# Moving three of eight bank products and some small sums from VectorE to ScalarE and GpSimd in a product-key feed-forward stage

## The edit

Banks 0, 2 and 4 of each tile are copied by ScalarE from PSUM to new SBUF buffers, which frees the PSUM half, and GpSimd multiplies them into `vals`; VectorE keeps banks 1, 3, 5, 6 and 7. GpSimd computes the candidate sums at the head of `decode`, and splits the experts' numbers into block and row (`divide`, four dependent operations instead of three). The waits follow.

```diff
+POOL_BANKS = (0, 2, 4)
+DVE_BANKS = (1, 3, 5, 6, 7)
+    weights = [sb(f"weights{x}", [P, CHUNK], F32) for x in range(len(POOL_BANKS))]
-    DECIDE, FOLD = 7, 3
+    DECIDE, FOLD, DIVIDE = 4, 3, 4
...
         def turn_choices(j):
             pe.wait_ge(deciding, DECIDE * (j + 1))
+            pe.wait_ge(dividing, DIVIDE * (j + 1))
...
-                pe.wait_ge(weighted, BANKS * i + k + 1)
+                if k - 2 in POOL_BANKS:
+                    pe.wait_ge(evicted, len(POOL_BANKS) * i + POOL_BANKS.index(k - 2) + 1)
+                elif k >= 2:
+                    pe.wait_ge(weighted, len(DVE_BANKS) * i + DVE_BANKS.index(k - 2) + 1)
...
         def up_product(i):
-            pe.wait_ge(weighted, 2 + BANKS * (i + 1))
+            pe.wait_ge(weighted, len(DVE_BANKS) * (i + 1))
+            pe.wait_ge(pool_weighted, len(POOL_BANKS) * (i + 2))
...
+        def evict(i, x):
+            act.wait_ge(weight_full, BANKS * i + POOL_BANKS[x] + 1)
+            act.wait_ge(pool_weighted, len(POOL_BANKS) * i + x + 1)
+            nc.scalar.copy(weights[x][:], weight_ps[:, POOL_BANKS[x] % 2, :]).then_inc(evicted, 1)
...
         def body(i, pair, par, ahead):          # ScalarE
+            evict(i, 0)
             if ahead >= 2:
                 copy_keys(i + 2)
+            evict(i, 1)
+            evict(i, 2)
             if ahead:
                 copy_choices(i + 1)
                 rectify(i + 1)
...
         def decode(j):                          # GpSimd
+            pool.wait_ge(topped, 2 * j + 1)
+            for a, b, o in candidates(tops[:, :, 0, :], tops[:, :, 1, :], cand):
+                last = nc.gpsimd.tensor_tensor(o, a, b, ALU.add)
+            last.then_inc(summed, 1)
...
+        def pool_weigh(i, x):
+            k = POOL_BANKS[x]
+            pool.wait_ge(rectified, 2 + BANKS * i + BANKS)
+            pool.wait_ge(evicted, len(POOL_BANKS) * i + x + 1)
+            v = vals[:].rearrange("p n (s t) -> p s n t", s=2)[:, :, :, BANK_PAIRS * k:BANK_PAIRS * (k + 1)]
+            nc.gpsimd.tensor_tensor(v, weights[x][:].rearrange("p (t s n) -> p s n t", s=2, n=BLOCKS), v, ALU.mult)\
+              .then_inc(pool_weighted, 1)
+
+        def divide(j):
+            n = DIVIDE * j
+            pool.wait_ge(deciding, DECIDE * (j + 1))
+            pool.wait_ge(choices_turned, j)
+            pool.sem_inc(passed, 1)
+            nc.gpsimd.tensor_scalar(choice[:, 1, :], expert[:], 1.0 / P, 0.5 - 0.5 / P, ALU.mult, ALU.subtract)\
+              .then_inc(dividing, 1)
+            pool.wait_ge(dividing, n + 1)
+            pool.sem_inc(passed, 1)
+            nc.gpsimd.tensor_scalar(choice[:, 1, :], choice[:, 1, :], FLOOR, FLOOR, ALU.add, ALU.subtract)\
+              .then_inc(dividing, 1)
+            pool.wait_ge(dividing, n + 2)
+            pool.sem_inc(passed, 1)
+            nc.gpsimd.tensor_scalar(choice[:, 0, :], choice[:, 1, :], -float(P), None, ALU.mult).then_inc(dividing, 1)
+            pool.wait_ge(dividing, n + 3)
+            nc.gpsimd.tensor_tensor(choice[:, 0, :], choice[:, 0, :], expert[:], ALU.add).then_inc(dividing, 1)
...
         def body(i, pair, par, ahead):          # GpSimd
             if ahead == 3:
                 copy_x(i + 3, 1 - par, True)
             if ahead >= 2:
                 decode(i + 2)
+            if ahead:
+                pool_weigh(i + 1, 0)
+                pool_weigh(i + 1, 1)
+                pool_weigh(i + 1, 2)
+            if ahead >= 2:
+                divide(i + 2)
...
-            for a, b, o in candidates(tops[:, :, 0, :], tops[:, :, 1, :], cand):
-                last = nc.vector.tensor_tensor(o, a, b, ALU.add)
-            last.then_inc(summed, 1)
...
             if step == 3:
+                dve.wait_ge(dividing, DIVIDE * j)
...
-            if step == 4:                       # and steps 5 and 6: the split, on VectorE
...
-            for k in range(BANKS):
+            for x, k in enumerate(DVE_BANKS):
                 if ahead >= 1:
                     weigh(i + 1, k)
-                if k == 1 and finish_before is not None:
+                if x == 0 and finish_before is not None:
                     finish(*finish_before)
-                if ahead >= 2 and k < DECIDE:
-                    decide(i + 2, k)
+                if ahead >= 2 and x < DECIDE:
+                    decide(i + 2, x)
```

## The computation

```python
q = (x @ Wq + bq).reshape(-1, N_HEADS, D_KEYS)          # 8 heads, 128 = 2 x 64
s1 = jnp.einsum('bhc,hnc->bhn', q[..., :64], keys[:, 0])  # 64 keys a side
s2 = jnp.einsum('bhc,hnc->bhn', q[..., 64:], keys[:, 1])
s1t, i1 = lax.top_k(s1, 8)
s2t, i2 = lax.top_k(s2, 8)
all_scores = (s1t[..., :, None] + s2t[..., None, :]).reshape(-1, 8, 64)
all_idx = (i1[..., :, None] * 64 + i2[..., None, :]).reshape(-1, 8, 64)
scores, best = lax.top_k(all_scores, 8)
indices = jnp.take_along_axis(all_idx, best, axis=-1)   # of 4096 experts
inner = jnp.einsum('bd,bhkd->bhk', x, w_down[indices])
vals = jax.nn.relu(inner) * jax.nn.softmax(scores, axis=-1)
out = jnp.einsum('bhk,bhkd->bd', vals, w_up[indices])
```

## The kernel as it stood

| what | value |
|---|---|
| time, median of 3 (lowest, highest) | 3752.89 us (3752.16, 3757.0) |
| the profiled execution: time, span | 3743.79 us, 3742.0 us |
| busy, share of the span | PE 83%, DVE 77%, ACT 38%, POOL 36% |
| feed-forward stage, 2600 to 3000 us: busy | PE 335.70, DVE 386.18, ACT 131.55, POOL 56.01 us |
| granted TensorE clock there | 0.94 |
| `weigh` (L1278, 128x512 f32), DVE | x512, mean 684 ns |
| `row_hot` (L1270), `sided` (L1263), DVE | x128 each, mean 2276 and 2286 ns |
| candidate sums (L1179), 2500 to 3500 us, DVE | 35 of 206 and 105 of 223 ns |
| splitting steps L1230, L1238, same stretch, DVE | mean 184 and 215 ns |
| weight loads (PEld L988) that follow idle time with no releaser shown, same stretch | 63.0 us, 42 times, longest 2.6 us |

### One profiled run, no edit

One profiled execution on the slowest core, in us unless ns is written; L12 is line 12 of the kernel. 1 busy time (PEld: TensorE's weight loads), 2 busy tenths in 40 slices (PEclk: granted clock), 3 DMA queues, 4 the chain that ended last, 5 costly groups with the idle time before them and its releaser, 6 DMA issues.

```text
span 3742.0 us, 79130 instructions
## 1 busy us (share of the span) xinstructions
PE 3087.6 (83%) x28105; PEld 2072.9 (55%) x28168; DVE 2885.2 (77%) x7872; ACT 1429.9 (38%) x2690; POOL 1330.4 (36%) x868
## 2 busy tenths in 40 slices
PE   6889888888888888888658888888888888888888
PEld 3334343343434334343247777777777777777777
DVE  3556656656665755666379999999999999999997
ACT  0444445444444544444323233233233333332332
POOL 0566646656565655656511111111111111111110
PEclk8999999999999999999879999999999999999999
DMA  2110111111011011011010000000000000000000
GB/s 55 36 36 22 34 35 31 25 37 35 19 38 36 21 35 36 24 31 36 20 36 3 2 2 3 2 2 2 3 2 2 3 2 2 2 3 2 2 3 4
DMA packets 60358, 67.84 MB, mean 18 GB/s; under 512 B 23090, under 2 KB 33231, under 8 KB 59999
## 3 DMA queue, kind: packets, MB, share of 16 engines
q1 hardware_dynamic: 60190, 65.56, 7.0%
HBM read 10.45 MB, written 4.19 MB: 4 GB/s over the span
## 4 chain that ended last, share of the span: by engine, by line
DVE 34%; issue 12%; PE 3%; DVEq 1%; ACT 0%; DMA 0%; SPq 0%; ACTq 0%
DVE ranks L1176 5%; DVE row_hot L1270 4%; DVE sided L1263 4%; DVE vals L1278 4%; DVE tops L1171 4%; DVE place L1189 2%; DVE block_hot L1251 2%; PE weight_ps L988 2%; DVE match L1194 1%; DVE best L1184 1%; DVE coded L1205 1%; DVE expert L1226 1%; DVE cand L1179 1%; DVE choice L1218 0%; PE up_ps L1000 0%
## 5 line engine op out<-in xcount | busy, mean ns | idle before, releaser
L663 DVE TENSOR_REDUCE maxima<-wide 128x1 f32<-128x768 f32 (+6 forms) x704 | 686.8, 1025 | 415.9 <-PE wide L389 413.9
L556 ACT ACTIVATE probs<-score 128x512 f32<-128x512 f32 (+3 forms) x1536 | 707.4, 490 | 697.0 <-PE score L416 370.0
L594 POOL TENSOR_TENSOR sums<-sums,probs 128x2048 f32<-128x2048 f32 (+3 forms) x256 | 776.1, 3032 | 118.1 <-ACT probs L556 94.7
L413 PE MATMUL score<-stack 98*128 98x512 f16 (+3 forms) x1536 | 506.8, 348 | 114.8 <-ACT probs L556 103.3
L988 PE MATMUL weight_ps<-sided,row_hot 128*128 128x64 f16 x8192 | 353.7, 203 | 288.1 <-DVE row_hot L1270 144.9
L1058 ACT ACTIVATE vals<-inner_ps 128x512 f32<-128x512 f32 x512 | 306.1, 598 | 669.4 <-PE inner_ps L975 669.4
L1102 POOL CAST ranksf<-ranks 128x128 f32<-128x128 uint32 x64 | 22.4, 350 | 1508.6 <-DVE ranks L1176 1508.6
L387 PE MATMUL wide<-stack 96*128 96x512 f16 (+3 forms) x1536 | 432.3, 357 | 127.1 <-DMA stack<-parts 96.9
L988 PEld LDWEIGHTS weight_ps<-sided,row_hot 128*128 128x128 f16 x8192 | 306.7, 104 | 370.1 <-DVE vals L1278 166.4
L975 PE MATMUL inner_ps<-xT,down 128*128 128x128 f32 x4096 | 479.5, 278 | 0.7 <-ACT vals L1058 0.7
L1000 PE MATMUL up_ps<-up,vals 128*128 128x128 f32 x4096 | 476.6, 278 | 0.0
(11 more groups left out here) (119 smaller groups left out, 3596.5 us busy)
## 6 DMA issues: line engine op xcount, KB each, us to landing
stack<-parts SPq DMA_DIRECT2D x768, 64.0 KB, 2.0
out_dram<-result SPq DMA_DIRECT2D x64, 64.0 KB, 1.5
down<-in_downT_dram SPq DMA_DIRECT2D x1, 2048.0 KB, 9.9
stack<-neg_parts SPq DMA_DIRECT2D x64, 8.0 KB, 1.8
x_next<-in_xT_dram SPq DMA_DIRECT2D x8, 116.0 KB
x_here<-in_xT_dram SPq DMA_DIRECT2D x8, 116.0 KB
peT<-in_peT_dram SPq DMA_DIRECT2D x1, 512.0 KB, 5.6
peb<-in_pe_dram SPq DMA_DIRECT2D x1, 512.0 KB, 6.7
```

The source lines that it names most:

```text
L413: mm = nc.tensor.matmul(e[:, 0:w], ks[0:EXACT + PARTS, h, P * kt:P * (kt + 1)], qs[0:EXACT + PARTS, h, q0:q0 + w], start=True, stop=not di ...
L556: nc.scalar.activation(probs[u % RING][:, h, 0:w], score[h % 2][:, 0:w], ACT.Exp)\
L594: nc.gpsimd.tensor_tensor(dst, dst, src, ALU.add).then_inc(pool_sums, 1)
L663: nc.vector.tensor_reduce(maxima[:, heads[0]:heads[0] + n, qt], src, AX_X, ALU.max)\
```

## Forecast, written ahead of the run

VectorE bounds the kernel before at 28.3 us a tile; after the change TensorE's loop takes 23.4 plus 4.9, again 28.3 us. Adding 0.35 us a tile for stalls, it predicted 3775 us, range 3680 to 3855.

## Measured

Slower: a run takes 4.6% more time than it did.

The changed kernel takes 3924.82 us (median; 3916.54 to 3929.29) against 3752.52 us beside it: a ratio of 1.0461, 95% interval 1.0432 to 1.0489. It is 172 us slower, 2.7 us for each of 64 tiles. The forecast had the direction, and with 3775 us one eighth of the size; the time lies 70 us above its range.

A forecast was written before the change was run, and what follows sets the result against it.

The forecast's parts named there:

- end of inner product to bank 2: TensorE's loop: bank 2 waits for ScalarE's copy behind table loads; 5.9 us every second tile, else 3.8, average 4.9.
- bank 2 to the transposes: TensorE's loop: expert reduction ends 5.5 us after bank 2, then GpSimd's split takes 2.3 us; 7.8 us together.
- the loop closes through TensorE, ScalarE and GpSimd: Feed-forward loop: work moved off VectorE enters TensorE's loop, 23.4 us from bank 2 plus 4.9 on average, 28.3 us.
- VectorE's saved 2.8 us a tile: VectorE loses three weighs (1.8 us), four candidate sums (0.6) and three small operations (0.4); this gain becomes waiting.
- a last term, 0.35 us a tile: TensorE stalls before weight loads, no releaser shown: VectorE's load hid part, the new loop will not; 0.35 us a tile added.
- the two products at full clock: TensorE after the split: choices' transposes 0.6 us, then up and inner product 15.0 us; 15.6 us together.
- whether GpSimd's multiplies fit before it: Between bank 2 and the expert reduction's end, some 5.5 us on: GpSimd's 512-element multiply, 1.27 us, fits before that.

## Looking back

### Why the direction was right and the size wrong

**The main cause, shown.** Moving three banks to ScalarE and GpSimd is what makes the change slow. With all eight banks on VectorE again, the sums and the split still on GpSimd, the kernel took 3687.05 us, 238 us less than the changed one and 64 us less than the kernel before. The move of the banks does two things to the chain that makes the next tile's choices: it stretches VectorE's small operations in that chain, and it takes away the weighs under which the rest of the chain was hidden. So TensorE stands idle for about 4 us in every tile ahead of the choices' transposes, and after that its clock is low for most of the up product. The first part alone does not explain it: with GpSimd's multiplies cut to an eighth the stretching was gone, and the hole was still 3.3 us.

TensorE's loop in three stretches, in us a tile, as means of all whole tiles from 2500 to 3500 us:

| stretch | forecast | before | changed | 16 products in the hole | multiplies cut to an eighth | all banks on VectorE |
|---|---|---|---|---|---|---|
| end of inner product to bank 2 | 4.9 | 5.8 | 4.5 | 4.5 | 4.6 | 4.8 |
| bank 2 to the transposes | 7.8 | 6.7 | 9.0 | 9.0 | 7.5 | 7.1 |
| transposes to end of inner product | 15.6 | 16.0 | 17.7 | 15.5 | 17.0 | 15.6 |
| whole loop (rounded by itself) | 28.3 | 28.5 | 31.2 | 29.0 | 29.0 | 27.4 |

**Right: the loop closes through TensorE, ScalarE and GpSimd.** The prediction said that VectorE's saved 2.8 us a tile would become waiting, since bank 2 waits for ScalarE's copy behind up to three table loads, and the transposes wait for GpSimd's split. From the end of the inner product to bank 2 it gave 5.9 and 3.8 us in alternate tiles; two tiles of the changed kernel show 5.9 (3002.19 to 3008.10) and 3.2 (3034.20 to 3037.44). VectorE's busy share of 2600 to 3000 us fell from 96.5% to 87%.

**Luck in the direction.** The forecast's loop came to 28.3 us, the same as its figure for the kernel before: by that sum alone nothing would change. It called for a slower kernel only by a last term, 0.35 us a tile for TensorE's stalls with no releaser before weight loads, and that term had no such stall to stand on: none longer than 0.3 us is left in the changed kernel except the wait of the transposes itself. The direction came true through two other steps, which the forecast had too short.

**The step that failed most: the two products at full clock.** The prediction took 0.6 us for the transposes and 15.0 us for the up and inner product, 15.6 us together, from a tile of the kernel before in which the clock was full. In the changed kernel the same row of work, from the start of the transposes to the end of the inner product, took 17.7 us on average: 2.1 us a tile more than forecast, and 1.7 more than in the kernel before, whose own mean was 16.0. The granted clock shows why: after the 4 us in which TensorE was idle it averaged 0.70 and 0.62 in two stretches of 5 us, a mixture of its two levels, 1.2 and 2.4 GHz, and was 1.00 afterwards. With 16 products of the identity in the hole, whose results nothing reads, and no wait removed, the granted clock was 1.00, the up product fell from the 8.46 and 9.01 us of two tiles to 7.31 us, and the time from 3924.8 to 3781.6 us. These 143 us (2.2 a tile) are not all of the change's making: the kernel before had a clock of 0.94 from 2600 to 3000 us (0.90 after the change) and lost part of them too. What the change added in this stretch is 1.7 us a tile, some 110 of the 172 us.

The Trainium skill, in TensorE: Matmul & The Clock Gate, section Part 1: The HAM clock gate, says that the throttled state is the default and activity releases it. By that rule, filling the wait gives the time back, and the run with filling agrees.

**The second step that failed: bank 2 to the transposes.** The prediction gave 7.8 us (5.5 to the end of the reduction of the experts' numbers, 2.3 for the split) and the changed kernel took 9.0 us. The split was sized about right: from 3014.72 to 3016.74 us in one tile, 2.0 us. The reduction was late, because the prediction only asked whether GpSimd's multiplies fit before it, not what they do to VectorE meanwhile. The product that makes `coded` took 1414 ns on average against 815, its first fold 1372 against 440, the scaling of the weights 987 against 266: 2.25 us a tile, of which part lies in time that VectorE had to wait anyway. With GpSimd's three multiplies cut to an eighth of their elements, and every wait kept, all three were back at 816, 440 and 268 ns and the time fell by 132 us to 3793.3 us. Of the 2.2 us a tile that this gave, 1.5 lie before the transposes, and the rest behind them, where the clock fell less. So it overlaps with the 143 us of the clock; the two don't add.

The trace shows how the two engines meet: in one tile the fold ran from 3010.00 to 3011.60 and the scaling from 3012.13 to 3013.12, while three multiplies stood back to back from 3008.19 to 3012.98. A scaling of 64 elements ended 0.14 us after the last multiply did. The weighs between them (PSUM and SBUF inputs) kept 682 ns, and the reciprocal between them (one SBUF input) took 190 ns on average against 192 before. The reduction kept its time too, but it runs after the multiplies have ended and tells nothing of them. The Trainium skill, in SBUF — State Buffer, section SBUF: two separate sides, has a port pair that a VectorE operation with two SBUF inputs and a GpSimd operation that reads SBUF can only hold one at a time. The rows agree in which operations grew and which did not; that this port pair is what they wait for is the page's account, which no run here tests by itself.

**Why GpSimd's split alone is not the cause.** With only the split returned to VectorE, as three steps behind the last weigh, the kernel still took 3849.0 us, 76 us less than the changed one but 101 us more than the kernel before, and TensorE's hole was still 3.0 us at a clock of 0.91. With the banks returned instead, the split on GpSimd was over 0.4 us before VectorE's last weigh. Nor does it help to step around the wait: with the up product ahead of the transposes the time was 3895.5 us, since TensorE then waited 2.5 us for the last weigh, ran the up product at 323 ns a matmul, and VectorE waited 3 us a tile for the transposes.

**What is left with the hole filled.** 34 us remain over the kernel before and 95 us over the one with its banks on VectorE. They are not in ScalarE's copy behind the table loads: from the end of the inner product to bank 2 the changed kernel takes 4.5 us, the one with its banks on VectorE 4.8 and the kernel before 5.8. They lie between bank 2 and the transposes, 9.0 us against 7.1 with the banks on VectorE; with the multiplies cut to an eighth it is 7.5 us, so most of that stretch's loss is the late reduction that GpSimd's multiplies cause. What stays open is what ScalarE's copies cost by themselves, since no run kept them without GpSimd's multiplies.

### What to carry to other kernels

When work leaves a saturated engine, cost not only the move but what the neighbours do in the meantime: here three multiplies of 1.65 us on GpSimd tripled a 0.44 us operation on VectorE and all but quadrupled one of 0.27 us, and both sat in the one chain that TensorE waited for. A small step handed to a slower engine is free only as long as the first engine has work left that the consumer also waits for; removing that work and handing over the step in one change undoes both. When a forecast opens a hole of some microseconds on TensorE, price the matmuls behind it at the lower clock too.

### What the runs showed that was not expected

- The matmuls after a hole of 4.0 us, of 3.0 and 3.3 us, and even of 2.5 us were slow: means of 311, 307, 297 and 323 ns in the up product, against 275 with the hole filled and 276 with 0.4 us of it left. The kernel before was idle for no longer than 2.4 us at a time from 2500 to 3500 us, and its clock fell too, if less (279 ns, 0.94). Useless matmuls in the hole made the whole kernel 3.6% faster.
- GpSimd's multiply of 512 elements in this layout took 1.65 us, against 1.27 us for the contiguous sum of the same size before. Contended or strided was not told apart.
- What VectorE's operations lose beside GpSimd's multiplies shows in no list of waits: it is inside their busy time (1372 ns for 440), and the idle time before them is 0.0.
